# First state pair split in halves, GpSimd's additions of states moved to TensorE

**Trace summary.** The page is one execution under the profiler, slowest core; times in us unless marked ns, Lnnn a source line. Parts: engine busy times, 40 slices in busy tenths (PEclk is TensorE's granted clock), DMA queues, the critical chain, the costliest instruction groups (busy, mean ns, idle before and its releaser), DMA issues.

```text
span 177.9 us, 4272 instructions; the slowest of 8 cores (176.2 to 177.9 us)
## 1 busy us (share of the span) xinstructions
PE 162.9 (92%) x1584; PEld 114.7 (64%) x1584; DVE 126.1 (71%) x274; ACT 110.3 (62%) x267; POOL 68.3 (38%) x108
## 2 busy tenths in 40 slices
PE   7798999497999998899899899999899999999994
PEld 2355376263746664345676467777686989979894
DVE  2593539999999999985569892887028971657362
ACT  2568869999994695202688767595666556215320
POOL 6298167958999968980283000000000000000000
PEclk9999699999999999999999999999999999999999
DMA  3980799722223341056431000000000000000000
GB/s 77 163 224 4 148 300 297 269 85 33 84 100 89 88 116 46 16 106 167 42 89 39 11 13 4 1 4 1 6 4 0 4 3 4 2 14 7 0 0 15
DMA packets 7785, 11.89 MB, mean 67 GB/s; under 512 B 2491, under 2 KB 5077, under 8 KB 7381
## 3 DMA queue, kind: packets, MB, share of 16 engines
q1 hardware_dynamic: 7357, 11.43, 25.4%
q10 hardware_dynamic: 408, 0.20, 0.5%
HBM read 10.46 MB, written 0.16 MB: 60 GB/s over the span
## 4 chain that ended last, share of the span: by engine, by line
PE 49%; issue 9%; ACT 7%; DVE 6%; POOL 4%; POOLq 0%; DVEq 0%; ACTq 0%
PE ps L1921 9%; PE ps L1936 8%; PE ps L1639 5%; PE ps L1842 4%; PE ps L1818 3%; PE ps L1831 3%; ACT hs L971 2%; DVE hs L1155 2%; PE ps L1868 2%; PE ps L1806 1%; POOL wy L646 1%; ACT k_stack L946 1%; PE ps L1880 1%; PE ps L1893 1%; PE ps L1848 1%
## 5 line engine op out<-in xcount | busy, mean ns | idle before, releaser
L1155 DVE TENSOR_TENSOR_SCAN hs<-dA,ps 128x1024 f32<-128x1024 f32 x16 | 36.4, 2278 | 2.2 <-PE ps L1624 2.2
L1639 PE MATMUL ps<-wy,ident 128*128 128x512 f32 x52 | 26.2, 608 | 3.4 <-POOL wy L646 2.1
L841 ACT ACTIVATE dA<-dts,a_neg 128x255 f32<-128x255 f32 x64 | 27.2, 504 | 0.4 <-DVE dts L1140 0.4
L1624 PEld LDWEIGHTS ps<-ident,hs 128*128 128x128 f32 x128 | 14.5, 141 | 8.4 <-issue 4.7
L1283 DVE TENSOR_REDUCE nm<-ps 128x1 f32<-128x384 f32 (+1 forms) x32 | 18.0, 616 | 2.7 <-PE ps L1819 2.7
L1624 PE MATMUL ps<-ident,hs 128*128 128x128 f32 x128 | 16.9, 275 | 2.2 <-ACT hs L829 1.8
L638 POOL TENSOR_TENSOR hs<-uT,bt 128x512 f32<-128x512 f32 x16 | 16.8, 1066 | 5.2 <-DVE uT L1251 5.1
L971 ACT ACTIVATE hs<-ps 128x768 f32<-128x768 f32 (+1 forms) x16 | 14.2, 915 | 5.8 <-PE ps L1834 5.8
L1534 PE MATMUL ps<-busy 128*128 128x512 bf16 x55 | 15.9, 410 | 1.2 <-DVE dA L1113 1.2
L1639 PEld LDWEIGHTS ps<-wy,ident 128*128 128x128 f32 x52 | 8.4, 190 | 12.6 <-POOL wy L646 6.6
L1936 PE MATMUL ps<-w,wy 128*128 128x128 f32 x128 | 16.0, 278 | 0.0
(11 more groups left out here) (269 smaller groups left out, 331.0 us busy)
## 6 DMA issues: line engine op xcount, KB each, us to landing
w<-c_flat SPq DMA_DIRECT2D x16, 256.0 KB, 3.7
w<-in_w SPq DMA_DIRECT2D x1, 2048.0 KB
mats<-in_mats SPq DMA_DIRECT2D x1, 1028.0 KB, 8.1
w<-in_w SPq DMA_DIRECT2D x1, 1024.0 KB
w<-in_w SPq DMA_DIRECT2D x1, 768.0 KB
k_stack<-parts_k SPq DMA_DIRECT2D x6, 64.0 KB
k_stack<-parts_k SPq DMA_DIRECT2D x9, 38.5 KB
x_tok<-in_x SPq DMA_DIRECT2D x2, 128.0 KB, 2.8
```

Source lines behind the costliest of these rows:

```text
L841: last = nc.scalar.activation(dA[:, order.index((c, p)) % DA_RING, d, n, 1:CH], dts[:, c, d, 1:CH], ACT.Exp, scale=a_neg[:, d, 2 * p + n:2 ...
L1155: scanned.by(nc.vector.tensor_tensor_scan(states, dA[:, k % DA_RING, :, :, :].rearrange("p d n t -> p (d n t)"), driven, 0.0, ALU.mult, AL ...
L1624: last = mm(ps[:, drive_bank(p) + d, at:at + P], scaled(p)[:, t, n, tile(d)], ident[:, :], start=(t == 1 and n == 0), stop=(t == 0 or c == ...
L1639: last = mm(two(ps[:, 5, :]), ident[:, :], wy[:, order.index((c, p)) % W_RING, :, n, :], start=(p == 0 and n == 0), stop=(p == PAIRS - 1 a ...
```

**Timings so far.**

| | before |
|---|---|
| time, median of 3 runs | 180.0 us (179.91 to 180.0) |
| profiled execution: its own time | 180.23 us |
| profiled execution: span of the slowest core | 177.9 us (cores 176.2 to 177.9) |
| TensorE busy | 162.9 us (92%) |
| VectorE busy | 126.1 us (71%) |
| ScalarE busy | 110.3 us (62%) |
| GpSimd busy | 68.3 us (38%) |

**Task.**

```python
def step(h, inp):                      # 256 channels, 16 states
    dt_t, B_t, C_t, x_t = inp
    dA = jnp.exp(dt_t[..., None] * A)
    dBx = dt_t[..., None] * B_t[:, None, :] * x_t[..., None]
    h = dA * h + dBx
    y_t = jnp.sum(h * C_t[:, None, :], axis=-1)
    return (h, y_t)
# before it: in-projection, causal convolution of 4 taps, silu,
#            x_dbl = xc @ W_xproj (dt, B, C), dt = softplus(dt @ W_dt + b_dt)
# behind it: y = (y + xc * Dp) * silu(z); out = y @ W_out
x = x + mamba(layernorm(x))
x = x + cross(self_attention(layernorm(x)))
x = x + experts(layernorm(x))
```

**Modification.** GpSimd makes no additions of states any more, and TensorE sums both states of all 16 steps. GpSimd weighs the second state of 11 steps where it was 9. In the second chunk ScalarE scales both tiles for pairs 2 to 7. The first step is split by channel half: softplus, u, turn, copy, scale, drive and scan are each done in two halves. The table load for silu comes ahead of the last tap of chunk 1, silu of z comes ahead of the copy of x_dbl, and four copies and the relu of chunk 0 move between ScalarE and VectorE. The second half of x is loaded from ScalarE's queue. GpSimd now waits for VectorE's weighing of the step before, carries states over two pairs at a time, and makes constants for the attention later. The diff, cut to its core:

```diff
...
-        scaled = lambda p: hs[:, p, :, :, :].rearrange("p d n t -> p (d n t)").rearrange("p (t n e) -> p t n e", t=CT, n=2)
+        by_turned = lambda ap: ap.rearrange("p d n t -> p (d n t)").rearrange("p (t n e) -> p t n e", t=CT, n=2)
+        scaled = lambda c, p: by_turned(hs[:, p, :, :, :] if (c, p) != (0, 0) else wy[:, W_RING - 1, :, :, :])
+        dt_bank = lambda c, d: 4 if c else d
+        turned_bank = lambda d: 4 if d else 7
...
-        POOL_WEIGHS = {(0, 1), (0, 3), (0, 4), (0, 6), (0, 7), (1, 1), (1, 3), (1, 5), (1, 6)}
-        POOL_ADDS = [(0, 0), (0, 2), (0, 5), (1, 0), (1, 2), (1, 4)]
-        last_add = lambda c: [s for s in POOL_ADDS if s[0] == c][-1]
+        POOL_WEIGHS = {(0, 1), (0, 4), (0, 6), (0, 7), (1, 0), (1, 1), (1, 2), (1, 3), (1, 4), (1, 5), (1, 6)}
+        ACT_SCALES = {(1, p) for p in range(2, PAIRS)}
...
-            sp.dma_start(x_tok[:, CT:T, :], xt[:, CT:T, :]).then_inc(x_in[1], 16)
...
+            def scale_first(d):
+                pool.wait_ge(xp_dve.sem, xp_dve.at((0, "b1")))
+                pool.wait_ge(ut_sb[0].sem, ut_sb[0].at("ut" if d else "ut0"))
+                scaled_sb[0].by(pool.tensor_tensor(scaled(0, 0)[:, 0, :, tile(d)], uT[:, 0, 0, tile(d)].unsqueeze(1).to_broadcast([P, 2, P]),
+                                                   bt[:, 0, 0, 0, :].unsqueeze(2).to_broadcast([P, 2, P]), ALU.mult), (0, 0) if d else "d0")
...
-            def add_second(c, p):
-                pool.wait_ge(weighed.sem, weighed.at((c, p)))
-                at = POOL_ADDS.index((c, p))
-                if POOL_ADDS[at - 1][1] == 0:
-                    if c:
-                        pool.wait_ge(pe_summed.sem, pe_summed.at((c - 1, PAIRS - 1)))
-                    so_far = wy[:, order.index((c, 0)) % W_RING, :, 1, :]
-                else:
-                    pool.wait_ge(pool_summed.sem, pool_summed.given)
-                    so_far = ysum[:, :, :]
-                pool_summed.by(pool.tensor_tensor(ysum[:, :, :], so_far, wy[:, order.index((c, p)) % W_RING, :, 1, :], ALU.add), (c, p))
...
-                pool.wait_ge(scanned.sem, scanned.at((0, p)))
-                carry.by(pool.tensor_tensor(carried[:, p, :, :], first_decay[:, p, :, :], hs[:, p, :, :, CH - 1], ALU.mult), p)
-
-            def first_key_parts():
+                pool.wait_ge(scanned.sem, scanned.at((0, p + 1)))
+                carry.by(pool.tensor_tensor(carried[:, p:p + 2, :, :], first_decay[:, p:p + 2, :, :], hs[:, p:p + 2, :, :, CH - 1], ALU.mult), p)
...
-            picks_q()
-            for s in order[0:SCALE_AHEAD]:
+            scale_first(0)
+            scale_first(1)
+            for s in order[1:SCALE_AHEAD]:
                 scale_turned(*s)
-            CARRY_AT = {(0, 3): (0, 1), (0, 4): (2, 3), (0, 5): (4, 5), (0, 6): (6,), (0, 7): (7,)}
+            CARRY_AT = {(0, 4): 0, (0, 5): 2, (0, 6): 4, (0, 7): 6}
             for s in order:
-                for p in CARRY_AT.get(s, ()):
-                    carry_state(p)
-                if nxt(*s, SCALE_AHEAD):
+                if back(*s):
+                    pool.wait_ge(weighed.sem, weighed.at(back(*s)))
+                if s in CARRY_AT:
+                    carry_state(CARRY_AT[s])
+                if nxt(*s, SCALE_AHEAD) and nxt(*s, SCALE_AHEAD) not in ACT_SCALES:
                     scale_turned(*nxt(*s, SCALE_AHEAD))
                 if s in POOL_WEIGHS:
                     weigh_second(*s)
-                elif s in POOL_ADDS and s[1]:
-                    add_second(*s)
-                if s == (0, 1):
-                    second_steps()
-                if s == (0, 7):
-                    picks_k()
-                if s == (1, 3):
-                    attn_xn0()
-                if s == (1, 2):
+                if s == (0, 2):
+                    second_dt()
+                if s == (0, 3):
+                    second_u()
...
+            act.dma_start(x_tok[:, CT:T, :], x.rearrange("(t p) d -> p t d", p=P)[:, CT:T, :]).then_inc(x_in[1], 16)
...
+            def softplus0(d):
+
+                act.wait_ge(dt_ps.sem, dt_ps.at((0, d)))
+                act.wait_ge(dt_sb.sem, dt_sb.at(f"relu{d}"))
+                soft.by(nc.scalar.activation(spa[:, d, :], ps[:, dt_bank(0, d), 0:CH], ACT.Abs, bias=col("bdt")[:, d:d + 1]), (0, "abs", d))
+                act.wait_ge(soft.sem, soft.at((0, "abs", d)))
+                soft.by(nc.scalar.activation(spa[:, d, :], spa[:, d, :], ACT.Exp, scale=-1.0), (0, "exp", d))
+                act.wait_ge(soft.sem, soft.at((0, "exp", d)))
+                soft.by(nc.scalar.activation(spa[:, d, :], spa[:, d, :], ACT.Ln, bias=1.0), (0, "ln", d))
...
+                for t in (1, 0) if (c, p) in ACT_SCALES else (1,):
+                    for n in range(2):
+                        last = nc.scalar.activation(scaled(c, p)[:, t, n, :], uT[:, c, t, :], ACT.Copy, scale=bt[:, c, p, t, n:n + 1])
...
+            nc.scalar.preload_act_table_set("silu_and_others")
             take_last_tap(1)
-            nc.scalar.preload_act_table_set("silu_and_others")
             silu_x(0)
             act.wait_ge(pre_ps.sem, pre_ps.at(("z", 1)))
+            silu.by(nc.scalar.activation(sz[:, :, :], ps[:, 4:6, :], ACT.Silu), "z")
             xp_copy(0)
-            silu.by(nc.scalar.activation(sz[:, :, :], ps[:, 4:6, :], ACT.Silu), "z")
             silu_x(1)
             nc.scalar.preload_act_table_set("natural_log_exp_and_others")
-            softplus(0)
-            xp_copy(1)
-            b_copy(0)
+            softplus0(0)
+            softplus0(1)
             act.wait_ge(dconst.sem, dconst.at("a_neg"))
-            decays(*order[0])
-            scale_turned(*order[0])
+            decays_first(0)
+            scale_first(0)
+            decays_first(1)
+            scale_first(1)
+            scale_turned(*order[1])
             decays(*order[1])
-            scale_turned(*order[1])
             scale_turned(*order[2])
             decays(*order[2])
             scale_turned(*order[3])
-            softplus(1)
-            relu_steps()
-            b_copy(1)
             for s in order:
                 if nxt(*s, DA_RING):
                     decays(*nxt(*s, DA_RING))
+                if s == (1, 3):
+                    a_rstd_of(0)
                 if nxt(*s, SCALE_AHEAD):
                     scale_turned(*nxt(*s, SCALE_AHEAD))
+                if s == (0, 0):
+                    softplus1()
+                    relu_steps()
+                if s == (0, 1):
+                    b_copy(1)
...
+            def first_steps(d):
+                dve.wait_ge(soft.sem, soft.at((0, "ln", d)))
+                dve.wait_ge(dt_sb.sem, dt_sb.at("relu1"))
+                dt_sb.by(nc.vector.tensor_tensor(dts[:, 0, d, :], dts[:, 0, d, :], spa[:, d, :], ALU.add), f"dt{d}")
+                dve.wait_ge(dt_sb.sem, dt_sb.at(f"dt{d}"))
+                dve.wait_ge(silu.sem, silu.at(("x", 0, d)))
+                dt_sb.by(nc.vector.scalar_tensor_tensor(out=u[:, 0, d, :], in0=dts[:, 0, d, :], scalar=col("valid"), in1=xc[:, 0, d, :],
+                                                        op0=ALU.mult, op1=ALU.mult), f"u{d}")
...
+            def scan_first(d):
+                dve.wait_ge(decay.sem, decay.at((0, 0) if d else "d0"))
...
-            copy_c_rows(0)
-            steps_dt(0)
-            dve.wait_ge(ut_ps.sem, ut_ps.at(0))
-            ut_sb[0].by(nc.vector.tensor_copy(uT[:, 0, :, :].rearrange("p t d -> p (t d)"), ps[:, 7, :]), "ut")
+            b_copy0()
+            first_steps(0)
+            xp_copy1()
+            ut_copy0(0)
+            first_steps(1)
             copy_c_rows(1)
-            scan(*order[0])
-            for s in order:
+            ut_copy0(1)
+            scan_first(0)
+            scan_first(1)
+            weigh(*order[0])
+            scan(*order[1])
+            for s in order[1:]:
...
-            keep_busy(5, 7)
...
+            def turn_first(d):
+                pe.wait_ge(silu.sem, silu.at("z"))
+                pe.wait_ge(c_rows_sb.sem, c_rows_sb.at(0))
+                pe.wait_ge(dt_sb.sem, dt_sb.at(f"u{d}"))
+                for t in range(CT):
+                    last = tr(ps[:, turned_bank(d), tile(t)], u[:, 0, d, tile(t)])
+                ut_ps.by(last, (0, d))
...
+            def drive_first(d):
+                pe.wait_ge(soft.sem, soft.at((0, "abs", d)))
+                pe.wait_ge(dt_sb.sem, dt_sb.at(f"relu{d}"))
+                for t in (1, 0):
+                    pe.wait_ge(scaled_sb[t].sem, scaled_sb[t].at((0, 0) if d else "d0"))
+                    for n in range(2):
+                        at = n * CH + t * P
+                        last = mm(ps[:, drive_bank(0) + d, at:at + P], scaled(0, 0)[:, t, n, tile(d)], ident[:, :],
+                                  start=(t == 1 and n == 0), stop=True, is_transpose=True, skip_group_check=True)
+                drive_ps.by(last, (0, 0) if d else "d0")
...
-                for n in range(1 if (c, p) in POOL_ADDS else 2):
```

(138 more changed lines are left out.)

70 lines of the change are left out of this document (32 added, 38 removed).

**Effect.** Faster: a run takes 1.1% less time than it did.

| | before | after |
|---|---|---|
| time, median | 180.0 us (4 runs, 179.91 to 180.83) | 178.23 us (4 runs, 177.97 to 178.4) |
| ratio after / before | | 0.989 (95% interval 0.9858 to 0.9922) |
| profiled execution: its own time | 180.23 us | 178.27 us |
| span of the cores | 176.2 to 177.9 us | 174.3 to 175.2 us |
| span of core 1 | 176.2 us | 174.5 us |

The change makes the kernel 1.8 us faster, 1.1%. Three of 30 further executions of the kernel before lay above 195 us, with four cores at a mean granted clock under 0.86, and count in no ratio. From the page of after: the span, the busy shares, and the groups that answer to the scan, the sums and the weighing.

The account below looks back on a forecast made before the run. The prediction had VectorE setting the pace, with TensorE's sums deciding the stage's end: 180.0 us, minus 3.3 left from the earlier first scan, plus 0.3 given back at the end, made 177.0 us, range 175.3 to 179.2.

Parts of the forecast that it names:

- VectorE sets the pace, TensorE follows with nearly as much work, and what comes behind is untouched: Scan stage: VectorE almost without a gap until its last weighing, TensorE's sums until 81.08 us; attention and experts untouched.
- Silu starts 0.9 us earlier by the table load, softplus 1.4 us: Before the first scan: silu's table load follows the copy at 8.61 us; silu about 0.9 us earlier, softplus about 1.4.
- The halves bring 3.5 us more, about 4.9 us at the first scan: First step split by halves: turn, copy, scale, drive and scan overlap, worth about 3.5 us more at the first scan.
- One to 2 us of that are lost again, by the weighing of step 0 ahead of the second scan and by ScalarE's decays for the fifth, and 3.3 us are left: After the first scan: step 0's earlier weighing and late decays for the fifth scan cost 1 to 2 us, leaving 3.3.
- The shorter weighing brings nothing, since TensorE decides: VectorE weighs both states in four steps, not six, 1.0 us less; TensorE decides the end, so 0.3 us is given back.

**Why the prediction was right about the time and wrong about the source.**

The prediction said 177.0 us (175.3 to 179.2), faster with a chance of 0.91. Measured: 178.23 us against 180.0, ratio 0.989 (0.9858 to 0.9922). The direction and the range held; 1.8 of the forecast 3.0 us came. It expected the whole gain from the earlier start and nothing from the moved sums. The traces show mostly the reverse. The main cause of the gain is VectorE's shorter weighing in chunk 1, which the moved sums allow: on core 1, counted from the end of the convolution, the changed kernel is 0.56 us ahead at the tenth scan (37.41 against 37.97 us), 1.94 at the last (57.19 against 59.13) and 1.90 at the gate. The first 0.56 us is what is left of the early start, the other 1.4 us is the weighing. Neither half shows in the time alone: with only the early, halved start, and GpSimd's work in its old order, the kernel took 180.01 us, with only the sums moved to TensorE 180.06 us.

- **VectorE sets the pace, TensorE follows with nearly as much work, and what comes behind is untouched.** This held. What follows the gate takes 96.7 us on core 1 after and 96.8 before. With two sums left out on TensorE (1.7 us of matmuls) the kernel took 177.04 us, and the stretch from first scan to gate shrank by about 0.75 us. So TensorE binds the end of chunk 1, and something else is less than a microsecond behind it.

- **Silu starts 0.9 us earlier by the table load, softplus 1.4 us.** The sizes held, the reason only in part. On core 1 silu started at 10.85 us instead of 11.63, and softplus at 15.52 instead of 16.74, 1.5 us earlier when counted from the end of the convolution. But with the load put back to its old place softplus lost only 0.24 us of this and the first scan 0.34 us, and the kernel took 178.45 us. The last silu waits for VectorE's convolution (13.76 us on core 1), and no table load moves that. What moved softplus is ScalarE's order: the two silus of chunk 1 stood behind the silu of z and started at 14.72 us, 1.22 us after the convolution; now only the second of them waits for the convolution and starts at once (13.79 us).

- **The halves bring 3.5 us more, about 4.9 us at the first scan.** Too large on core 1. From softplus to the first scan it took 7.61 us before and 5.57 after, 2.0 us less; with the 1.5 us above the first scan came 3.5 us earlier, counted from the end of the convolution. The forecast read its rows on the slowest core of before. There the first scan moved by 4.5 us (26.03 to 21.54 us), since the clock was low early on in the kernel before; no core of the changed kernel's profile shows that.

- **One to 2 us of that are lost again, by the weighing of step 0 ahead of the second scan and by ScalarE's decays for the fifth, and 3.3 us are left.** This is the step that failed. On core 1, 3.0 of the 3.5 us are gone by the tenth scan, and not for these two reasons. Eight weighings stand ahead of the tenth scan in both kernels, so the first of them only changed its place. The decays for the fifth scan ended at 34.13 us, while VectorE was in a weighing until 34.97. VectorE's rows give the loss instead. The first scan in two halves takes 3.2 us with the wait between them, where one instruction took 2.3: about 1.0 us. The eight weighings take 9.73 us where they took 7.85: 1.9 us. Of this about 0.5 us is one more weighing of two states in chunk 0 (step (0,3)), and the rest are collisions with GpSimd, below. With the early start alone and GpSimd's work in its old order it was the same: 0.57 us were left at the tenth scan and 0.52 at the last. With GpSimd's additions of states put back into the order of work of the changed kernel it was far worse, 187.76 us: GpSimd's u of chunk 1 and its scaling of the attention's input came late, TensorE waited 2.95 and 2.26 us for them, and four sums behind each wait took 3.44 and 3.62 us instead of 1.88.

- **The shorter weighing brings nothing, since TensorE decides.** Wrong in the changed kernel. Between the tenth and the last scan lie three weighings that took 1.21, 1.21 and 1.22 us and take 0.67, 0.95 and 0.68; they give 1.3 us of the 1.4 us by which the lead grows there. With the early start alone this stretch did not get shorter (21.21 us; 21.16 before, 19.78 after). With the moved sums alone it got 0.5 us shorter (20.65 us), and that was lost again behind the last scan: VectorE's last three weighings took 3.31 us instead of 2.69 before and 1.87 after, beside GpSimd's split of the attention's first keys. So the moved sums pay only together with something else of the change. Whether that is the early start or GpSimd's new order, which holds that split back behind the last weighing, is not shown: the moved sums with the new order and the old start were not run.

- **A loss that the prediction had no term for: VectorE's weighing collides with GpSimd.** After, on core 1, a weighing at 32.91 us took 2.06 us where 1.20 is usual, and one at 49.51 took 1.74 where 0.68 is usual, each time beside a GpSimd instruction that had started just before (32.62 us, 1.27 long; 49.42 us, 1.28 long): 0.86 + 1.06 = 1.9 us of VectorE's time. The scans took 2.27 to 2.29 us whatever GpSimd did. The Trainium skill, page "SBUF — State Buffer", section "Who interferes with whom", says that a VectorE instruction with two SBUF inputs contends with a GpSimd instruction that reads SBUF, and that the one issued first keeps the shared pair for its whole length. By that rule the trace agrees: 32.62 + 1.27 = 33.89 us plus 1.20 is 35.09, and the weighing ended at 32.91 + 2.06 = 34.97. The scan has one input in SBUF and one in PSUM, and did not slow. The kernel before has such collisions too, but its eight weighings lose only about 0.9 us by them (at the usual 0.68 and 1.20 us), so about 1.3 us is new. A scan half that starts earlier can thus be worth almost nothing: with the first scan in one instruction, which started 1.6 us later, the kernel took 178.09 us, because the weighing then missed most of the collision (1.31 us).

**What to carry to other kernels.**

When several engines are nearly full in the same stage, an earlier start is not a gain yet: look at the lead scan by scan, and add up the engine's own instructions to see what uses it up. Undo each half of a change alone; here neither half was worth anything that the times resolve, and an engine's order of work that suits one division of labour cost 4% under another. A half that is run alone should keep the order of work that suits it, or the run tests two things. Read a starting point on a core with an undisturbed clock as well as on the slowest core, before counting how much of it can go.

**What the runs showed that was not expected.**

- Two late results on GpSimd cost far more than their waits: TensorE waited 2.95 and 2.26 us, four sums behind each took 3.44 and 3.62 us instead of 1.88, at half the clock, and the whole kernel 187.76 us instead of 180.01 with the same work in another order.
- The second half of x comes through ScalarE's queue now, and the statistics of the first half start at 3.13 to 3.67 us over the cores after. They start at 2.86 to 3.12 us over the cores of the run with only the sums moved, which has the old queue, and at 2.92 to 3.12 us on seven cores of the kernel before (3.74 on core 3). The convolution ended at 13.57 to 14.30 us after and 13.31 to 14.16 before, so this may return a few tenths of a microsecond. It was not tried by itself.
- In the kernel before, three cores had a granted clock of 0.94 between 26 and 57 us, and their stretch from first scan to gate was still 55.1 us, as on the others: a low clock in a part where VectorE sets the pace cost nothing.
- A low clock ahead of the first scan did cost. Cores 0 and 3 of the kernel before had 0.85 and 0.86 between 12 and 20 us, and their first scan came 11.9 us after the end of the convolution instead of 10.8 to 11.1 us; the difference stayed until the gate. All eight cores of the changed kernel had 1.00, and 7.30 to 7.34 us. Among the 27 further executions of the kernel before, 19 had a core with a mean clock under 0.985 and a median of 180.33 us, the other 8 had 179.47 us; no core of the changed kernel's four was under 0.999. So part of the 1.8 us may be this. That the change is what removes the low clock is not shown: with the old start and the moved sums no core's profile had it before the first scan either.
